# Layer 2's opening: a first piece of four images, and two DMA queues for the first two block groups

## The diff under test

The pieces that VectorE normalizes and SyncE stores become 4, 4, 8, 8 and 8 images (they were four of 8). The centres of the first four images are computed ahead of the first piece, those of the others ahead of the second. Group 0 is loaded block by block once the first piece is stored, blocks 0, 2 and 4 by SyncE and 1 and 3 by ScalarE, each block in three transfers. A pair of blocks of group 0 has a semaphore of its own. Group 1 is loaded by ScalarE, in three transfers as before, once the second piece is stored. SyncE issues the stores of the later pieces and the table `cst3` behind its own loads.

```diff
+        PIECES = ((0, 4), (4, 8), (8, 16), (16, 24), (24, 32))
...
-                groups = [[0, NI], [1, 32]]
-                link(nc.vector.tensor_tensor(at(CENTRE, [[32, NI], [1, 32]]), at(BI, [[1, NI], [0, 32]]), at(DV, groups), mult), dve, "dve")
-                link(nc.vector.tensor_tensor(at(CENTRE, [[32, NI], [1, 32]]), at(MN, groups), at(CENTRE, [[32, NI], [1, 32]]), sub), dve, "dve")
-                img, pad, grp = [[128, 8], [4, 32], [1, 4]], [[NP_, 8], [4, 32], [1, 4]], [[0, 8], [1, 32], [0, 4]]
-                for q in range(4):
-                    o, x = XP + HALO + 8 * NP_ * q, XR + 1024 * q
-                    link(nc.vector.tensor_tensor(at(o, pad), at(x, img), at(CENTRE + 256 * q, [[32, 8], [1, 32], [0, 4]]), sub), dve, "dve")
+
+                def centre(n0, n1):
+                    c, groups = [[32, n1 - n0], [1, 32]], [[0, n1 - n0], [1, 32]]
+                    link(nc.vector.tensor_tensor(at(CENTRE + 32 * n0, c), at(BI + n0, [[1, n1 - n0], [0, 32]]), at(DV, groups), mult), dve, "dve")
+                    link(nc.vector.tensor_tensor(at(CENTRE + 32 * n0, c), at(MN, groups), at(CENTRE + 32 * n0, c), sub), dve, "dve")
+
+                for n0, n1 in PIECES:
+                    if n0 < 8:
+                        centre(n0, 4 if n0 == 0 else NI)
+                    m = n1 - n0
+                    o, x = XP + HALO + NP_ * n0, XR + 128 * n0
+                    img, pad, grp = [[128, m], [4, 32], [1, 4]], [[NP_, m], [4, 32], [1, 4]], [[0, m], [1, 32], [0, 4]]
+                    link(nc.vector.tensor_tensor(at(o, pad), at(x, img), at(CENTRE + 32 * n0, [[32, m], [1, 32], [0, 4]]), sub), dve, "dve")
                     nc.vector.tensor_tensor(at(o, pad), at(o, pad), at(RS, grp), mult).then_inc(S["xp2_raw"], 1)
...
+        def first_block(eng, block_):
+
+            for shift in range(3):
+                src = bass.AP(tensor=scratch_x2, offset=block_ * RB * (NI * NP_ + 2) + shift, ap=[[NI * NP_ + 2, RX], [1, BLK]])
+                eng.dma_start(at_part(x_rows, block_ * BLK + RX * shift * x_rows.shape[1], [[1, BLK]], RX), src).then_inc(S[f"first_blocks{block_ // 2}"], 16)
...
-                sp.wait_ge(S["xp2_stored"], 48 if u < 2 else 96)
+                sp.wait_ge(S["first_stored"], 48)
+                if u:
+                    sp.wait_ge(S["second_stored"], 16)
+                if u >= 2:
+                    sp.wait_ge(S["xp2_stored"], 16 * (len(PIECES) - 2))
+                if u == 0:
+                    for block_ in (0, 2, 4):
+                        first_block(sp, block_)
+                    return
...
-            for q in range(4):
-                sp.wait_ge(S["xp2_raw"], q + 1)
-                lo, hi = 8 * NP_ * q + (2 if q else 0), 8 * NP_ * (q + 1) + 2
-                sp.dma_start(scratch_x2.ap()[2 * HALO:2 * HALO + H, lo:hi], at(XP + lo, [[1, hi - lo]])).then_inc(S["xp2_stored"], 16)
-                if q == 0:
+            for i, (n0, n1) in enumerate(PIECES):
+                sp.wait_ge(S["xp2_raw"], i + 1)
+                lo, hi = NP_ * n0 + (2 if i else 0), NP_ * n1 + 2
+                sp.dma_start(scratch_x2.ap()[2 * HALO:2 * HALO + H, lo:hi], at(XP + lo, [[1, hi - lo]])).then_inc(S[("first_stored", "second_stored", "xp2_stored")[min(i, 2)]], 16)
+                if i == 0:
                     load_blocks(0)
-                    load_blocks(1)
...
             whole_round(act, "act", 32)
+            act.wait_ge(S["first_stored"], 48)
+            first_block(act, 1)
+            first_block(act, 3)
+            act.wait_ge(S["second_stored"], 16)
+            for shift in range(3):
+                src = bass.AP(tensor=scratch_x2, offset=BLK + shift, ap=[[NI * NP_ + 2, RX], [RB * (NI * NP_ + 2), NB], [1, BLK]])
+                act.dma_start(at_part(x_rows, NB * BLK + RX * shift * x_rows.shape[1], [[BLK, NB], [1, BLK]], RX), src).then_inc(S["blocks_loaded1"], 16)
...
-                    pe.wait_ge(S[f"blocks_loaded{g % 2}"], 48 * (g // 2 + 1))
+                    if g == 0:
+                        pe.wait_ge(S[f"first_blocks{k // 2}"], 48 * min(2, NB - k // 2 * 2))
+                    else:
+                        pe.wait_ge(S[f"blocks_loaded{g % 2}"], 48 * (g // 2 + g % 2))
```

More of the change, by code:

```diff
@@ L302, in build @@
             first_in first_psum first_factors root_set power_in rstd_ready pre_gelu gelu_ready out_factors out_ready x_done
-            taps_loaded lines_made lines_stored mats_loaded bias_loaded edges_made xp2_raw xp2_stored pads_ready
-            blocks_loaded0 blocks_loaded1 up_psum up_copied y_ready dn_psum dn_last_psum dn_copied dn_last_copied
+            taps_loaded lines_made lines_stored mats_loaded bias_loaded edges_made xp2_raw first_stored second_stored xp2_stored pads_ready
+            first_blocks0 first_blocks1 first_blocks2 blocks_loaded0 blocks_loaded1 up_psum up_copied y_ready dn_psum dn_last_psum dn_copied dn_last_copied
             out2_psum x2_done
@@ L484, in modes_at, with load_blocks @@
             return at(XM + NXM * (u // 2 % NXB) + 2 * KR * half + 8 * (u % 2) + 4 * j, [[4 * KR, 65], [2, 2], [1, 2]], 64 * half, 64 * half + 64)
+        def first_block(eng, block_):
+            for shift in range(3):
+                src = bass.AP(tensor=scratch_x2, offset=block_ * RB * (NI * NP_ + 2) + shift, ap=[[NI * NP_ + 2, RX], [1, BLK]])
+                eng.dma_start(at_part(x_rows, block_ * BLK + RX * shift * x_rows.shape[1], [[1, BLK]], RX), src).then_inc(S[f"first_blocks{block_ // 2}"], 16)
         @block.sync
         def _(sp):
-            def load_blocks(u):
-                sp.wait_ge(S["xp2_stored"], 48 if u < 2 else 96)
+            def load_blocks(u, sp=sp):
+                sp.wait_ge(S["first_stored"], 48)
[7 more added lines that the diff above has]
+                    return
                 if u >= 2:
@@ L563, in _ @@
                 assert rows * pitch % n == 0
-                sp.dma_start(flat, at(ZERO, [[1, n]], 0, rows * pitch // n)).then_inc(S["xp2_stored"], 16)
-            for q in range(4):
-                sp.wait_ge(S["xp2_raw"], q + 1)
-                lo, hi = 8 * NP_ * q + (2 if q else 0), 8 * NP_ * (q + 1) + 2
-                sp.dma_start(scratch_x2.ap()[2 * HALO:2 * HALO + H, lo:hi], at(XP + lo, [[1, hi - lo]])).then_inc(S["xp2_stored"], 16)
-                if q == 0:
+                sp.dma_start(flat, at(ZERO, [[1, n]], 0, rows * pitch // n)).then_inc(S["first_stored"], 16)
+            for i, (n0, n1) in enumerate(PIECES):
[3 more added lines that the diff above has]
+                if i == 0:
                     load_blocks(0)
-                    load_blocks(1)
             sp.dma_start(sb[:, CK:CK + NCONST3], io["cst3"]).then_inc(S["k_loaded"], 16)
```

## The computation

```python
def _gn(v, G=32, eps=1e-5):
    g = v.reshape(B_, H_, W_, G, C_ // G)
    m = jnp.mean(g, axis=(1, 2, 4), keepdims=True)
    s = jnp.var(g, axis=(1, 2, 4), keepdims=True)
    return ((g - m) / jnp.sqrt(s + eps)).reshape(v.shape)

def _L2_conv_ref(x, bias, up_filter, dn_filter):
    x = (x + bias).reshape(B * C, 1, H, W)
    x = jnp.repeat(jnp.repeat(x, 2, axis=2), 2, axis=3)
    x = _conv_same(x, up_filter)
    x = jax.nn.leaky_relu(x, negative_slope=0.2) * np.sqrt(2.0)
    x = _conv_same(x, dn_filter)
    return x[:, :, ::2, ::2].reshape(B, C, 128, 128)

x = x + _L2_conv_ref(_gn(x), L2_conv_bias, L2_conv_up_filter, L2_conv_dn_filter)
```

## The kernel as it stood

| | |
|---|---|
| time, median of 3 runs (lowest, highest) | 955.52 us (952.43, 956.8) |
| the profiled execution: time, span of its slowest core | 953.74 us, 952.0 us |
| spans of the 8 cores in it | 939.7 to 952.0 us |
| busy: TensorE, VectorE, ScalarE, GpSimd | 80%, 59%, 27%, 38% |
| chain of waits that ended last: PE, DVE, POOL, ACT, issue, DMA | 61%, 19%, 7%, 5%, 3%, 3% |
| the first matmuls of layer 2 (L1202): idle before, released by | 20.2 us, the load of `x_rows` from `scratch_x2` |
| DMA over the whole span | 60.46 MB, mean 64 GB/s |

### Profiler output for the unedited kernel

One profiled execution on the slowest core, in us unless ns is written; L12 is line 12 of the kernel. 1 busy time (PEld: TensorE's weight loads), 2 busy tenths in 40 slices (PEclk: granted clock), 3 DMA queues, 4 the chain that ended last, 5 costly groups with the idle time before them and its releaser, 6 DMA issues.

```text
span 952.0 us, 20677 instructions; the slowest of 8 cores (939.7 to 952.0 us)
## 1 busy us (share of the span) xinstructions
PE 757.3 (80%) x8412; PEld 543.4 (57%) x8412; DVE 560.0 (59%) x1575; ACT 257.1 (27%) x627; POOL 359.3 (38%) x501
## 2 busy tenths in 40 slices
PE   0676999999985278699999998208999999577896
PEld 0653766698874264376669887203344444357794
DVE  3896589657587687758957669571111211463462
ACT  0321022234655322002223575501211111041110
POOL 6784288626345863438854645510000000100000
PEclk9999799989885587889989996558999999889898
DMA  7653011110000056201100000037379970048501
GB/s 207 158 85 77 3 46 47 47 54 2 2 1 1 22 115 94 60 9 46 49 14 2 2 2 1 0 100 204 97 130 139 156 152 1 1 90 173 107 13 30
DMA packets 84619, 60.46 MB, mean 64 GB/s; under 512 B 49128, under 2 KB 69772, under 8 KB 84396
## 3 DMA queue, kind: packets, MB, share of 16 engines
q1 hardware_dynamic: 84525, 59.14, 29.2%
HBM read 47.30 MB, written 8.86 MB: 59 GB/s over the span
## 4 chain that ended last, share of the span: by engine, by line
PE 61%; DVE 19%; POOL 7%; ACT 5%; issue 3%; DMA 3%; SPq 1%; DVEq 0%; POOLq 0%
PE bank L1202 8%; PE bank L1090 6%; PE bank L1220 5%; PE bank L1057 5%; PE bank L1284 3%; PE bank L1035 3%; PE bank L1159 3%; PE bank L1069 3%; PE bank L1302 3%; DVE columns L1409 2%; PE bank L1207 2%; POOL columns L613 2%; PE bank L1118 2%; DVE low_columns L394 2%; ACT columns L884 2%
## 5 line engine op out<-in xcount | busy, mean ns | idle before, releaser
L711 POOL TENSOR_TENSOR columns<-columns 128x128 f32<-128x128 f32 (+1 forms) x272 | 121.5, 449 | 76.7 <-DVE columns L1460 75.2
L1460 DVE TENSOR_TENSOR columns<-bank,columns 128x384 f32<-128x384 f32 (+1 forms) x272 | 126.5, 536 | 17.7 <-PE bank L1057 17.7
L1671 DVE SCALAR_TENSOR_TENSOR columns<-bank,columns 128x512 f32<-128x512 f32 x40 | 26.1, 688 | 129.1 <-ACT columns L898 129.1
L613 POOL TENSOR_TENSOR columns<-columns 128x132 f32<-128x132 f32 (+4 forms) x70 | 56.4, 805 | 100.3 <-DVE columns L1510 89.7
L1202 PE MATMUL bank<-x_rows,up_mats 120*128 120x512 f32 x160 | 76.1, 619 | 20.2 <-DMA x_rows<-scratch_x 20.2
L768 POOL MEMSET columns<- 128x4160 f32 x1 | 3.6, 3565 | 190.7 <-DVE low_columns L1676 190.7
L338 PE MATMUL bank<-low_columns 128*128 128x8 f32 (+2 forms) x72 | 15.1, 330 | 71.1 <-DVE low_columns L394 58.4
L1057 PE MATMUL bank<-columns,low_columns 96*128 96x384 bf16 (+1 forms) x272 | 64.5, 336 | 6.0 <-DVE columns L1460 2.0
L723 POOL TENSOR_TENSOR low_columns<-low_columns 128x8 f32<-128x8 f32 (+1 forms) x32 | 64.0, 2005 | 9.2 <-DVE low_columns L367 7.3
L1202 PEld LDWEIGHTS bank<-x_rows,up_mats 120*128 120x128 f32 x160 | 29.3, 193 | 61.5 <-issue 61.3
L1090 PE MATMUL bank<-columns 128*32 128x128 f32 (+1 forms) x1632 | 59.6, 281 | 0.4 <-POOL columns L711 0.3
(11 more groups left out here) (212 smaller groups left out, 1517.8 us busy)
## 6 DMA issues: line engine op xcount, KB each, us to landing
x_rows<-scratch_x SPq DMA_DIRECT2D x24, 418.8 KB
columns<-in_w3r SPq DMA_DIRECT2D x14, 520.0 KB, 11.9
columns<-in_w3i SPq DMA_DIRECT2D x14, 520.0 KB, 17.0
columns<-scratch_xb SPq DMA_DIRECT2D x32, 192.0 KB
scratch_xn<-columns SPq DMA_DIRECT2D x8, 512.0 KB, 3.8
columns<-scratch_xn SPq DMA_DIRECT2D x8, 512.0 KB, 11.2
low_columns<-in_x SPq DMA_DIRECT2D x4, 512.0 KB, 7.8
columns<-columns SPq DMA_DIRECT2D x18, 108.0 KB, 2.3
```

Of the source, the lines that this page charges most:

```text
L613: link(nc.gpsimd.tensor_tensor(o, a, b_, op), gp, "pool")
L711: nc.gpsimd.tensor_tensor(form(1), form(0), form(1), add).then_inc(S["comb_ready"], 1)
L1460: v.tensor_tensor(sb[:, o:o + n], bank[(0, 1, 2, 7)[c % 4]][:, 0:n], sb[:, x:x + n], mult).then_inc(S["bx_ready"], 1)
```

## Timing with the edit

The edit hardly moved the run time (+0.41%).

The changed kernel took 959.59 us (median of 20 runs) against 956.19 us (median of 20 runs of the kernel before); ratio 1.0041, 95% interval 1.0025 to 1.0058. It is slower, by 2.4 to 5.5 us. Ratios and means of spans leave out the executions, here three of 20 with 1001 to 1023 us, in which half of the cores ran at a lower granted clock. The profiled execution took 954.25 us; its slowest core, core 0, has a span of 952.4 us.

What follows compares the result with a forecast made beforehand. TensorE stands idle until layer 2's first blocks return from DRAM, then carries the chain; the third pair, waiting for group two, gains about 4 us and all behind it shifts alike: 951.8 us, range 946.5 to 956.5.

Steps and rivals of the forecast that it cites:

- The first store starts 3.5 us earlier: Layer 2's opening: VectorE first works on 1,280 of 4,096 elements per partition, an estimated 1.7 us, so the store starts earlier.
- the first pair some ten us earlier: Layer 2's first pair of blocks waits for only two blocks, 0.51 of 1.28 MB, and starts near 636 to 637, not 646.47.
- The second store lands at 24.2 to 25.2: Second piece's store, issued behind SyncE's nine loads and sharing the engines with 1.28 MB, lands near 641 to 642.
- The second group takes ten us at half share and 250 GB/s and a latency of two: ScalarE's load of block group two, 1.28 MB beside stores and a constant table, lands near 653 to 654.
- The third pair waits for the second group, and gains 4 us: Layer 2's third pair holds a block of group two, waits for all of it, and gains about 4 us, not 10.
- The clock may fall in a pause ahead of it, 1.9 us at stake: TensorE's pause ahead of the third pair may lower the clock: first eight matmuls took 5.54 us, later ones 3.65.
- The strongest way to the other side: Stores and table take two thirds of the engines, group two lands near 659, TensorE restarts cold, 3 us lost: 958.5 us.

## Review

### Why the prediction was wrong

It forecast 951.8 us (946.5 to 956.5), a gain of about 4 us; measured were 959.59, a ratio of 1.0041 (1.0025 to 1.0058) to the kernel before.

**The main cause.** The load of the second block group, which the middle of the third pair waits for, ran beside up to 2.93 MB that nobody needed yet: three stores of 0.55 MB and a table of 1.28 MB for the next layer, issued by SyncE ahead of it from another queue. With those held back until the group had landed, and nothing else altered, the changed kernel became 0.66% faster than the one before (ratio 0.9934, 0.9902 to 0.9966), and the stretch from the group norm's first instruction to the first down matmul fell from 56.5 to 47.9 us (54.8 before). TensorE's clock made a loss of what was left: the stop that the late load caused ended in a restart at about half the clock. With TensorE kept busy through the wait, the same transfers in place, the ratio was 0.9984 (0.9966 to 1.0001).

Point by point, in us after the first statistics instruction of layer 2's group norm, means of eight cores (the prediction's own times less 616.8):

- *The first store starts 3.5 us earlier, the first pair some ten us earlier, at 19.2 to 20.2.* The store started 3.1 us earlier, the pair at 21.1, 8.0 earlier than before: nearly right.
- *The second store lands at 24.2 to 25.2, behind SyncE's nine loads.* ScalarE, released by it, issued the second group at 25.7, half a microsecond behind the later bound: nearly right. Nor does this hop set the outcome: with pieces of eight images and no second store in the way the group was issued 4.2 us sooner and first used 0.65 us later (ratio 1.0022, 0.9991 to 1.0052).
- *The second group takes ten us at half share and 250 GB/s and a latency of two, and lands at 36.2 to 37.2.* This is the step that failed. It was first used at 41.7, 16.0 us behind its issue. The forecast cited no row for the half share or the 250 GB/s. With stores and table held back the load took 10.2 us (11.3 in the slowest core), a mean of 126 GB/s, so the 12 us put down for half the engines were little more than it needs alone. In the changed kernel's slowest core the DMA engines moved 219 GB/s while the table was still under way, and 112 in the last 6.6 us, when it had landed and the group's load was left with a DMA share of 0.44. With the table alone held back the group was first used at 37.0, where the forecast had it, and the kernel was 0.43% faster than the one before, about the 4 us forecast: the rest of the sum held.
- *The third pair waits for the second group, and gains 4 us.* Only its second half waits, which started at 42.5 before; it gained 0.9.
- *The clock may fall in a pause ahead of it, 1.9 us at stake.* The mechanism was right, but it was left out of the sum, and it measured more. From the start of the pair's second half to the first down matmul lie 12.3 us at full clock (54.8 less 42.5), 14.8 with the change: 2.5 us lost, which turns 0.9 us gained into 1.7 lost. In the slowest core the granted clock had a mean of 0.87 in the stop and 0.83 in the 14.9 us behind it, and four matmuls took 3.78 us instead of 1.99; in core 1 it was 0.50, the lower of the two levels (1.2 GHz), for the first 5.8 us behind a stop of 5.99.
- *The strongest way to the other side: stores and table take more of the engines, the group lands near 659, TensorE restarts cold, 958.5 us.* This is the way it went: the group landed at 659.4 in the slowest core, TensorE restarted at a low clock, and the kernel took 959.59 us. That the times agree so closely is in part luck: the restart cost 2.5 us, the opening lost 1.7 and not 3, and no run shows where the rest of the loss lies. No run measured the share of two thirds. The way was held to be the less likely one, without a row that said how a load from a second queue shares the engines.

Why the kernel before didn't suffer from the same bytes: it issued the second group in SyncE's queue, right behind the first and ahead of the stores and the table. The second group landed there at 38.5, 9.5 us behind the first and 4.0 us ahead of its first use. The table landed 20.1 us after its issue in the slowest core; with the change, 11.2, and 6.5 us ahead of the group that was issued 1.25 us behind it from another queue. No run put the group back into SyncE's queue and left the rest of the change in place, so the part of the queue's order is read from these landings and not shown by itself. The Trainium skill's page "DMA: Bandwidth & Descriptors" (Issuing engines are not separate DMA queues) says that transfers run on the same 16 DMA engines and interleave, whichever engine started them. The runs agree: with the table held back the group was used 11.9 us behind its issue, with the stores held back 12.9, and 16.0 with both in its way.

Of the two competitors neither is the cause alone: with the table held back the ratio was 0.9957 (0.9935 to 0.9978), with the stores held back 0.9929 (0.9901 to 0.9957). A stop of 1.5 us, as was left in core 0 of either kernel, cost no clock: four matmuls took 1.99 us behind it. They took that in seven of eight cores with the table held back, and in six with the stores held back, and so each gave most of the gain.

What stays open: in the profiled executions the opening (up to the first down matmul) holds 1.7 us of the loss, over the timed runs the mean of the cores' spans grew by 2.5 us and the ratio allows 2.4 to 5.5. Keeping TensorE busy shortened the stretch by 1.9 us, and the time by more than that. No run shows where the rest lies. The small transfers of two queues weren't measured by themselves; with the stores and the table held back they do no harm that shows.

### What to carry to other kernels

A transfer moved to a queue of its own can lose its place ahead of what the old queue had in line: before moving a load that a stage waits for, list what it will run beside, and hold back what is needed later. Opening a stage early gains only as far as its second batch of data arrives in time; find the first instruction that needs that batch and price its landing by a load that ran in company, not by a share of the peak. And where TensorE would start early only to stop again, add the slower restart to the sum, not to the footnotes.

### What the runs showed of the hardware

- One load of 1.29 MB, in three transfers of 40 rows each, took 10.2 us alone, 16.0 beside stores and a table issued ahead of it, and 20.8 where it was issued 1 to 4 us ahead of them from another queue, with pieces of eight images and the first group's blocks still under way (means of eight cores).
- In the last 6.6 us of that load, when the table had landed, the DMA engines were busy for a share of 0.44 at 112 GB/s in one core, where the opening's peak was 336 GB/s at 0.94 (639 to 646 us). With stores and table held back its best 2 us in one core had a share of 0.66 at 248 GB/s. For each of its transfers of 40 rows the trace records ten completions, for the table on 128 rows sixteen; in core 0 of the kernel before, six of these sixteen had come by 37.6 us, and the other ten from 43.8 on. The Trainium skill's page "DMA: Bandwidth & Descriptors" (Why a DMA increments its semaphore by 16 and not by 1) says that a transfer is split over the largest number of engines, up to 16, that divides the outer dimension on both sides, which for 40 rows is ten. The ten completions agree, and six of the table's pieces ahead of the rest fit six engines that the loads left free; that more rows would make this load faster, no run shows.
- Stops of 4 to 8 us cost 2.5 us (mean of eight cores) behind them, a stop of 1.5 us in one core each of two kernels none; with pieces of eight images a stop of 5.33 us in one core left not only the rest of its pair but the next pair slow as well (5.58 us for eight matmuls, 3.72 at full clock). The Trainium skill's page "TensorE: Matmul & The Clock Gate" (HAM oscillation — how this bites in real kernels) describes waits for DMA behind which TensorE starts at half the clock; the trace agrees, with 3.78 us for four matmuls against 1.99.
